# Seven of sixteen shared-expert units placed among the routed tiles of a fused attention and mixture-of-experts block

### Which function is being tuned?

```python
def reference(...):
    x = x + attn(layernorm(x))
    x = x + ffn(layernorm(x))

def ffn(xt):
    scores = softmax(xt @ gate_w.T)
    idx = top_k(scores + gate_b, 2)
    cw = sum(one_hot(idx, 8) * scores[idx])
    h1 = einsum('td,efd->etf', xt, w1) + b1
    h3 = einsum('td,efd->etf', xt, w3) + b3
    y = einsum('etf,edf->etd', swiglu(h1 * h3), w2) + b2
    routed = einsum('te,etd->td', cw, y)
    shared = swiglu((xt @ sw1.T + sb1) * (xt @ sw3.T + sb3)) @ sw2.T + sb2
    return routed + shared
```

### What does the change do?

The list `units` is built in another order: a shared unit follows tiles 14, 17, 20, 23, 26, 29 and 32; the other nine shared units follow the last tile as before. The functions that turn a tile or a batch into its place in the list look it up there, and ScalarE copies a tile's turned rows wherever the next unit is a tile.

```diff
+MIXED = 7
...
-    units = [("t", j) for j in range(NT)] + [("s", n) for n in range(NB)]
+    units = []
+    for j in range(NT):
+        units.append(("t", j))
+        if j >= FULL and (j - FULL) % 3 == 2 and (j - FULL) // 3 < MIXED:
+            units.append(("s", (j - FULL) // 3))
+    units += [("s", n) for n in range(MIXED, NB)]
...
         def unit_of(j):
-            return j
+            return units.index(("t", j))
 
         def unit_of_batch(n):
-            return NT + n
+            return units.index(("s", n))
...
                 copy_h3(u, 0)
-                if u + 1 < NT:
+                if u + 1 < NU and units[u + 1][0] == "t":
                     to_xT(u + 1)
```

### What did one profiled run look like?

One profiled execution on the slowest core, in us unless ns is written; L12 is line 12 of the kernel. 1 busy time (PEld: TensorE's weight loads), 2 busy tenths in 40 slices (PEclk: granted clock), 3 DMA queues, 4 the chain that ended last, 5 costly groups with the idle time before them and its releaser, 6 DMA issues.

```text
span 513.7 us, 8094 instructions
## 1 busy us (share of the span) xinstructions
PE 458.0 (89%) x2178; PEld 295.6 (58%) x2178; DVE 414.3 (81%) x1382; ACT 267.7 (52%) x537; POOL 319.8 (62%) x341
## 2 busy tenths in 40 slices
PE   1799999999999976879589999999999999999990
PEld 1466777777677756645346555555565554554450
DVE  4356888888888785669649999999999998689977
ACT  3557777767777753344334554554554544333420
POOL 5000475777777756667747777777777777759400
PEclk9999999999999997779979999999999999999995
DMA  8950125245222229223836666675666621189604
GB/s 243 313 96 22 48 72 202 86 138 175 73 73 70 79 78 302 87 68 85 263 125 179 195 188 192 187 207 171 188 203 182 180 80 51 51 268 362 214 2 143
DMA packets 61774, 76.37 MB, mean 149 GB/s; under 512 B 8544, under 2 KB 43744, under 8 KB 61600
## 3 DMA queue, kind: packets, MB, share of 16 engines
q1 hardware_dynamic: 52640, 57.08, 38.2%
q0 software_dynamic: 9088, 18.76, 10.6%
HBM read 44.69 MB, written 32.55 MB: 150 GB/s over the span
## 4 chain that ended last, share of the span: by engine, by line
PE 59%; DVE 29%; issue 6%; SPq 2%; ACT 2%; DMA 2%; DVEq 0%; ACTq 0%
PE bank L1008 31%; PE bank L928 9%; PE bank L1031 8%; PE bank L897 4%; DVE acc L547 4%; DVE stats L498 3%; PE bank L923 2%; DVE a_diag L536 2%; DVE mv L503 2%; DVE r_idx L574 2%; DVE lin L684 1%; PE bank L901 1%; DVE gate_act L672 1%; DVE acc L716 1%; DVE r_top L570 1%
## 5 line engine op out<-in xcount | busy, mean ns | idle before, releaser
L825 POOL DMA_INDIRECT res<-o_sb,ids_of x156 | 156.8, 1005 | 53.3 <-issue 47.2
L819 POOL DMA_INDIRECT disp<-ynb,slot x128 | 128.5, 1004 | 97.1 <-DVE slot L605 61.8
L1008 PE MATMUL bank<-xT,wt 128*128 128x512 f32 x312 | 151.4, 609 | 12.1 <-DMA wt<-wpack 8.6
L1008 PEld LDWEIGHTS bank<-xT,wt 128*128 128x128 f32 x312 | 54.5, 195 | 52.2 <-issue 42.1
L1008 PE MATMUL bank<-ynT,shared_w 128*128 128x512 f32 x128 | 57.6, 592 | 0.0
L1031 PEld LDWEIGHTS bank<-wt,act 128*128 128x128 f32 x312 | 40.9, 191 | 18.7 <-issue 17.9
L692 DVE SCALAR_TENSOR_TENSOR act<-lin,glu 128x512 f32<-128x512 f32 x55 | 43.0, 781 | 1.9
L1031 PE MATMUL bank<-wt,act 128*128 128x128 f32 x312 | 41.1, 275 | 0.0
L441 ACT ACTIVATE glu<-gate_act 128x512 f32<-128x512 f32 x55 | 34.2, 621 | 9.3 <-DVE gate_act L675 9.3
L961 PE MATMUL bank<-arena 128*128 128x128 f32 (+2 forms) x224 | 39.0, 328 | 0.0
L435 ACT ACTIVATE xT<-bank 128x512 f32<-128x512 f32 x39 | 23.3, 597 | 26.3 <-PE bank L897 26.3
(11 more groups left out here) (161 smaller groups left out, 853.2 us busy)
## 6 DMA issues: line engine op xcount, KB each, us to landing
wt<-wpack SPq DMA_DIRECT2D x39, 386.0 KB, 3.3
xg_all<-disp SPq DMA_DIRECT2D x39, 260.0 KB, 3.6
acc<-in_x SPq DMA_DIRECT2D x16, 256.0 KB, 5.3
ynb<-ynb SPq DMA_DIRECT2D x16, 256.0 KB, 3.1
arena<-res SPq DMA_DIRECT2D x8, 512.0 KB, 6.3
xg_all<-res SPq DMA_DIRECT2D x8, 512.0 KB, 7.1
out<-acc SPq DMA_DIRECT2D x16, 256.0 KB, 4.3
res<-o_sb,ids_of POOLq DMA_INDIRECT x156, 3.1
```

Of the source, the lines that this page charges most:

```text
L819: pool.indirect_dma_start(out=disp, out_offset=bass.IndirectOffsetOnAxis(ap=slot[:, n, k, c:c + 1], axis=0), in_=ynb[b][:, k, c], in_offse ...
L825: pool.indirect_dma_start(out=res, out_offset=bass.IndirectOffsetOnAxis(ap=ids_of[:, j % 16, c:c + 1], axis=0), in_=o_sb[j % NO][:, c], in ...
L1008: pe.matmul(bank[k][:], w[:, k * P:(k + 1) * P], x, start=True, stop=True).then_inc(up_mm, 1)
```

### What were the times without the change?

| | |
|---|---|
| Time, median of 3 | 514.75 us (511.78 to 515.62) |
| Profiled execution | 515.41 us, span 513.7 us |
| PE busy | 458.0 us (89%) |
| DVE busy | 414.3 us (81%) |
| POOL busy | 319.8 us (62%) |
| ACT busy | 267.7 us (52%) |
| Mean granted TensorE clock | 0.962 of full speed |
| HBM | 44.69 MB read, 32.55 MB written |

### What was predicted before the run?

The prediction took TensorE to set the pace from tile 12 on, its sum unchanged by the reordering. It added 2 us for VectorE's slip: 514.75 + 2, given as about 516.5 us, range 512.5 to 521.0.

### Did it help?

Change in run time: +0.68%.

The changed kernel takes 518.45 us (median of 8 runs, 516.33 to 519.46) against 514.88 us before (median of 8). The ratio is 1.0068, 95% interval 1.0042 to 1.0094: slower by 3.6 us, less than 1%. The profiled execution took 516.52 us, with a span of 514.8 us.

The account below looks back on a forecast made before the run.

Parts of the forecast that it names:

- The class: Whole kernel: time within 1% of before, chance 0.76; slower by over 1% 0.18, faster by over 1% 0.06.
- The tile stretch neither gains nor loses: Among the tiles: TensorE has no gap, so seven shared units cost 7 x 4.95 = 34.6 us in either place.
- GpSimd catches up: Behind the tiles: GpSimd trails by about 3 us, not 22; its additions run from about 476 to 502, not from 455.0.
- Its additions then slow VectorE in the last units: Last five shared units: under GpSimd's additions a unit takes VectorE 5.8 us against TensorE's 4.95, with no units behind.
- the slip of 3.3 us in four units: Shared units behind the tiles: VectorE's slip, partly caught up before, no longer is; 2 us added.
- The tail behind the last unit stays at 12 us: Kernel end: last batches' results are loaded by about 505, before VectorE's final additions need them; 12 us tail unchanged.
- The way to a clear loss: Last 43 us: final additions wait for squeezed loads, or GpSimd begins later than 476; 5 us more, 522 us.

### Why was the prediction right, and which term it missed?

Forecast: 516.5 us, within 1%. Measured: 518.45 us against 514.88, slower by 0.68% (interval 0.42 to 0.94%). The class held, and so did the mechanism, GpSimd's additions slowing VectorE at the end. The size did not: the loss was put at 2 us, a guess with no sum behind it (and 514.75 + 2 is 516.75), and is 3.6. The main cause of the loss is that GpSimd's additions now lie under the last unit.

- *The tile stretch neither gains nor loses, since TensorE is full there.* Right. The windows of the changed kernel from 280 to 455 us show TensorE busy all the time at full clock. From the fifth tile's rows to the third shared unit's gate behind the tiles it is 164.55 us before, and 199.33 - 7 x 4.95 = 164.68 us after. With GpSimd's additions cut to almost nothing the two orders take 512.17 and 512.75 us.
- *GpSimd catches up, and its additions begin 21 us later (476, not 455), since 34.6 us of moved work are partly paid by removed backlog.* Right: they begin at 472.99 in an execution that was 2.5 us ahead, so at 475.5 on the scale of before. But the backlog removed is 14.2 us (GpSimd's last scatter ends 22.2 us behind the last tile's rows before, 8.0 us after), not the forecast 19 us (22 less 3), which left out the last tile's own 5.2 us of scatters. The forecast time of 476 had them in.
- *Its additions then slow VectorE in the last units, with nothing behind to catch up.* This is the main cause of the loss, and the runs show it: the old order, with nothing changed but GpSimd's additions held back until 49 of 55 units have handed over their rows, takes 517.82 us against 514.77. A shared unit takes VectorE 5.7 us (487.67 to 493.39 in the changed kernel) instead of TensorE's 4.95 while GpSimd adds. With the additions cut to almost nothing, the changed kernel's last unit is as short as before (5.34 us from gate to row addition, against 8.67 in full), although the DMA engines are as busy (share 1.11 in both).
- *Before, the slip of 3.3 us in four units was partly caught up in the units behind; now it isn't, so 2 us more.* This is where the sum went wrong. Up to the last unit's gate the slip is the same in both kernels: 13 unit steps in the old order take 66.24 us (429.39 to 495.63), 1.9 us over 13 x 4.95, of which 3.3 arose and 1.4 were won back; 6 steps in the new order take 31.74 us (461.65 to 493.39), 2.0 us over 6 x 4.95, with fewer steps under the additions and nothing won back. So the slip counted to that gate adds 0.15 us and not 2. What is new is paid inside the last unit, where TensorE has no other work to lay over VectorE's: from gate to `act` 5.79 us against 3.67, that is 2.1 us. That the guess of 2 us comes near this term is luck; no such term stood in the sum.
- *The tail behind the last unit stays at 12 us.* Right: from the start of the last row addition to the end it is 12.7 us in both (500.97 to 513.7 and 502.06 to 514.8). But ahead of it a second term is missing from the sum: the clock. Waiting 4.12 us for the slowed VectorE, TensorE fell to 1.2 GHz, and its last bias and down product took 2.8 us instead of 1.6: 1.2 us. With four products of 128x512 put into that wait, whose result nobody reads, the granted clock stayed at 1.00 and the two took 1.6 us again; that the whole kernel gains the 1.2 us (517.14 us against 518.45) is within the noise of the medians.
- *The way to a clear loss, final additions that wait for loads,* didn't happen: VectorE's 14 final additions run back to back in both kernels (9.45 and 9.46 us).

The sum as measured: 2.1 us (VectorE in the last unit) + 1.2 us (clock) + 0.3 us (all ahead of the last gate: 0.15 from the slip and 0.13 from the tiles, each too small to be told from noise) = 3.6 us, from one trace of each kernel.

That VectorE's `tensor_scalar` in SBUF grows from 0.43 to 1.34 us and `act<-lin,glu` from 0.69 to 1.63 us beside GpSimd's additions, while `acc<-bank,acc` stays at 0.68 us, agrees with the Trainium skill, "SBUF — State Buffer", section "Who interferes with whom". It says that a VectorE instruction contends with a GpSimd one that reads SBUF if it has two SBUF inputs or runs in a two-port mode, and doesn't if it has at most one outside those modes. Here one input of `acc<-bank,acc` comes from PSUM, and of `act<-lin,glu` both lie in SBUF. The `tensor_scalar` has one input, so the rule fits it only if it ran in a two-port mode; no row here names its mode.

### What carries over to other kernels?

When work is reordered, ask which work of another engine thereby comes to lie under the last unit. A slowdown that costs less under middle units, where the pacing engine has products to lay over it, is paid in full under the last one, and here a wait of 4 us there cost the matmuls behind it their clock as well. Against kernels without them, the same 18 additions of GpSimd cost 2.6 us under middle units (514.77 against 512.17 us) and 5.7 us under the last ones (518.45 against 512.75 us). Taking away the backlog of an engine that isn't on the path, as here 14 us of GpSimd's, brought no time: before, its additions had ended at 481.2, when the gates of four shared units were still to come (482.15 to 495.63), and nothing at the end waited for them.

### What did the runs show of the hardware that was not expected?

One idle stretch of TensorE of 4.1 us, behind more than 10 us in which it was nearly always busy, was enough for the clock to fall from 2.4 to 1.2 GHz, in the changed kernel and with the held-back additions alike (windows of the changed kernel: granted clock 1.00 to 495, 0.50 from 499). It fell at different points of the same wait: in windows of 0.5 us it is 1.00 up to 496.5 and 0.50 from 497.0 in the changed kernel, whose wait began at 495.1, and 1.00 up to 499.5 and 0.50 from 500.0 with the held-back additions, where the wait began at 496.4. Before, the wait in the same place was 0.59 us and the down product ran at full clock. A wait of 0.71 us, with the filling products, left it at full clock too.
